# A block's retention scaled on POOL and turned by plain transposes, with the rounds of the layers ordered anew

## The edit

`turn_z` on TensorE added the bias and turned the sum in one go: products of `Gbi` and of `Z` with the identity, summed in the accumulator. Now POOL multiplies `Z` by the roots and adds `Gbi` (`group_norm`, which was one multiplication on VectorE without the bias), and `turn_z` makes two plain transposes of `Z`. The roots of the group norm are one POOL instruction of 16 columns in place of two of 8. The products `project` are split in two with waits of their own, the causal masks go in the order 2, 1, 0, 3, `add_retention` and `add_ffn` are parted from the statistics behind them, and the final additions are parted from `add_ffn` as `finish`. The calls of a round stand in a new order on all four engines. `PLAN` has other counts: the old one takes at most 6 pieces a round and has none left for the rounds 16 and 17; the new one takes 4 to 8 a round, and 5 and 4 in the last two.

Of the four functions `round` the diff shows the new calls; the old ones stand in the kernel above.

```diff
--- before.py
+++ after.py
...
 SLOTS = 8
+MASK_ORDER = [2, 1, 0, 3]
 PLAN = [
-    0, 1, 1, 1, 1, 1, 1, 0,
-] + 3 * [
-    1, 1, 0, 1, 1, 1, 1, 0,
-] + 13 * [
-    1, 1, 0, 1, 1, 1, 1, 0,
-] + [
-    1, 0, 0, 0, 0, 0, 0, 0,
-    0, 0, 0, 0, 0, 0, 0, 0,
+    0, 2, 2, 0, 1, 1, 0, 1,
+    1, 2, 1, 0, 0, 3, 0, 0,
+    0, 1, 2, 0, 0, 0, 1, 1,
+    2, 0, 0, 1, 1, 0, 2, 0,
+    1, 0, 0, 1, 0, 0, 2, 0,
+    0, 1, 1, 0, 0, 1, 1, 0,
+    0, 2, 1, 0, 0, 2, 0, 0,
+    2, 0, 0, 1, 1, 0, 1, 1,
+    0, 1, 0, 1, 1, 0, 0, 2,
+    0, 2, 1, 0, 1, 0, 0, 1,
+    0, 1, 0, 1, 0, 0, 1, 1,
+    0, 1, 0, 1, 0, 1, 1, 0,
+    1, 1, 1, 0, 0, 2, 0, 0,
+    1, 1, 1, 0, 0, 1, 1, 0,
+    0, 2, 1, 0, 0, 1, 0, 1,
+    1, 1, 0, 1, 0, 0, 0, 1,
+    1, 1, 1, 1, 1, 0, 1, 2,
+    0, 0, 1, 1, 0, 2, 0, 1,
+    0, 1, 1, 1, 1, 0, 0, 0,
 ]
...
         weighed = sem("weighed")
         var_read = sem("var_read")
         var_root = sem("var_root")
+        z_scaled = sem("z_scaled")
         z_ready = sem("z_ready")
         zT_ps = sem("zT_ps")
         zT_ready = sem("zT_ready")
...
         for e in range(1, EARLY):
             head += [("up0", e, 0), ("down0", e - 1, 0), ("up0", e, 1), ("down0", e - 1, 1)]
         head += [("down0", EARLY - 1, b) for b in range(NB)]
+        def masked(m, *groups):
+            return m * NR + max(MASK_ORDER.index(r) for r in groups) + 1
         DOWNS1 = NB * (E1 + 1)
...
                         pe.wait_ge(qh_copied, m)
                     transposes(QK_BANK, 0, xh, tiles(m % NA)).then_inc(into_ps, 1)
-                def project(m):
+                def project(m, dst, j):
                     l, s = m // NA, m % 2
+                    for k in range(2):
+                        last = mm(dst[:, k * T:(k + 1) * T], hT[:, (2 * s + k) * P:(2 * s + k + 1) * P],
+                                  wqkvg[:, l, j * T:(j + 1) * T], start=True, stop=True)
+                    return last
+                def project_qk(m):
+                    pe.wait_ge(into_copied, m + 1)
+                    project(m, QK_BANK, 0).then_inc(qk_ps, 1)
+                def project_vg(m):
                     pe.wait_ge(into_copied, m + 1)
                     if m:
-                        pe.wait_ge(att_ready, m * NR - 1)
-                    for j, (dst, done) in enumerate(((QK_BANK, qk_ps), (VG_BANK, vg_ps))):
-                        for k in range(2):
-                            last = mm(dst[:, k * T:(k + 1) * T], hT[:, (2 * s + k) * P:(2 * s + k + 1) * P],
-                                      wqkvg[:, l, j * T:(j + 1) * T], start=True, stop=True)
-                        last.then_inc(done, 1)
+                        pe.wait_ge(att_ready, masked(m - 1, 2))
+                    project(m, VG_BANK, 1).then_inc(vg_ps, 1)
                 def turn_qk(m):
                     s = m % 2
...
                 def retain(m, q):
                     s = m % 2
-                    pe.wait_ge(att_ready, m * NR + 2 * q + 2)
+                    pe.wait_ge(att_ready, masked(m, 2 * q, 2 * q + 1))
                     heads = range(4 * q, 4 * q + 4)
                     for k in range(2):
                         c = q * T + k * P
...
                 def turn_z(m):
                     s = m % 2
-                    pe.wait_ge(g_scaled, m + 1)
                     pe.wait_ge(z_ready, m + 1)
                     if m + 1 < LB:
-                        pe.wait_ge(att_ready, (m + 2) * NR)
-                    for src in (Gbi, Z):
-                        for j, k in enumerate(tiles(s)):
-                            last = mm(Z_BANK[:, j * P:(j + 1) * P], src[:, k], W["ident"][:, :], start=(src is Gbi and j == 0),
-                                      stop=(src is Z), skip_group_check=True)
-                    last.then_inc(zT_ps, 1)
+                        pe.wait_ge(att_ready, masked(m + 1, 3))
+                    transposes(Z_BANK, 0, Z, tiles(s)).then_inc(zT_ps, 1)
                 def out_project(m):
                     l = m // NA
...
                              [W["w21"][:, (2 * l + j) * P:(2 * l + j + 1) * P] for j in range(2)], range(2)).then_inc(w2_ps, 1)
                 def round(h):
...
                     if h == -1:
                         sum_rows(passes - 1, 1)
...
+                    if 0 <= h < LB:
                         scores(h)
...
+                    if 0 <= h + 1 < LB:
                         turn_into(h + 1)
                     fill(h, 0)
                     if h == -1:
                         spread(passes - 1, 1)
...
+                    fill(h, 1)
+                    if 0 <= h + 1 < LB:
+                        project_qk(h + 1)
+                        project_vg(h + 1)
+                    if 0 <= h < LB:
                         retain(h, 0)
...
+                    if 0 <= h - 2 < LB:
+                        turn_mid(h - 2)
+                    if 0 <= h < LB:
+                        retain(h, 1)
+                    fill(h, 2)
                     if h == -1:
                         attention_out(passes - 1, 1)
...
+                    if 0 <= h - 2 < LB:
+                        hidden(h - 2)
                     fill(h, 3)
...
+                    if 0 <= h < LB:
+                        turn_y(h)
+                    if 0 <= h - 1 < LB:
+                        turn_z(h - 1)
+                    if 0 <= h + 1 < LB:
+                        turn_qk(h + 1)
+                    if 0 <= h - 2 < LB:
                         last_product(h - 2)
...
                     fill(h, 4)
...
+                    if 0 <= h + 1 < LB:
                         state(h + 1)
+                    if 0 <= h - 1 < LB:
+                        out_project(h - 1)
                     fill(h, 5)
...
                     fill(h, 6)
                     fill(h, 7)
...
                     A(Hh, FFN_BANK[:, :].rearrange("p (j t) -> p j t", j=2), ACT.Gelu_apprx_tanh).then_inc(gelu_ready, 1)
                 def round(h):
...
+                    if 0 <= h + 1 < LB:
                         copy_into(h + 1)
                     fill(h, 0)
...
+                    fill(h, 1)
+                    if 0 <= h + 1 < LB:
+                        gates(h + 1)
+                    if 0 <= h - 2 < LB:
+                        copy_mid(h - 2)
+                    if 0 <= h + 1 < LB:
+                        values(h + 1)
+                    if 0 <= h < LB:
+                        retained(h)
+                    if 0 <= h - 2 < LB:
                         gelu(h - 2)
...
+                    if 0 <= h < LB:
+                        square(h)
+                    if 0 <= h - 1 < LB:
+                        copy_z(h - 1)
                     fill(h, 2)
...
+                    if 0 <= h + 1 < LB:
+                        copy_qk(h + 1)
                     fill(h, 3)
...
                     fill(h, 4)
...
                     fill(h, 5)
                     fill(h, 6)
                     fill(h, 7)
...
                     l, s = m // NA, m % 2
                     pool.wait_ge(g_ready, m + 1)
-                    if m >= 2:
-                        pool.wait_ge(zT_ps, m - 1)
                     k = slice(2 * s, 2 * s + 2)
                     for dst, name in ((Gsc, "gn_s"), (Gbi, "gn_b")):
                         row = W[name][:, l * P:(l + 1) * P].unsqueeze(1).to_broadcast([P, 2, P])
                         last = G.tensor_tensor(dst[:, k], Gs[:, k], row, ALU.mult)
                     last.then_inc(g_scaled, 1)
-                def group_roots(m, k):
+                def group_norm(m):
                     s = m % 2
-                    heads = slice(H1 * k, H1 * (k + 1))
+                    z, bias = (t[:, 2 * s:2 * s + 2].rearrange("p k (h d) -> p (k h) d", h=H1) for t in (Z, Gbi))
+                    pool.wait_ge(var_root, m + 1)
+                    pool.wait_ge(weighed, m + 1)
+                    G.tensor_tensor(z, z, rr[:, s].unsqueeze(2).to_broadcast([P, 2 * H1, DH1]), ALU.mult).then_inc(z_scaled, 1)
+                    pool.wait_ge(z_scaled, m + 1)
+                    G.tensor_tensor(z, z, bias, ALU.add).then_inc(z_ready, 1)
+                def roots_into(m):
+                    roots("into", m + NA)
+                def group_roots(m):
+                    s = m % 2
                     pool.wait_ge(var_read, m + 1)
-                    G.tensor_tensor(rr[:, s, heads], rv[:, s, heads], W["minus_half"][:, 0:H1], ALU.pow).then_inc(var_root, 1)
+                    G.tensor_tensor(rr[:, s], rv[:, s], W["minus_half"][:, 0:2 * H1], ALU.pow).then_inc(var_root, 1)
                 def round(h):
...
                     fill(h, 0)
+                    if 0 <= h - 1 < LB:
+                        group_norm(h - 1)
                     fill(h, 1)
...
+                    if 0 <= h - 2 < LB - NA:
+                        roots_into(h - 2)
                     fill(h, 2)
+                    fill(h, 3)
                     if h == -1:
                         between(passes - 1)
...
                     fill(h, 4)
...
```

(146 more changed lines are left out.)

## The program it belongs to

```python
def _retention(x, Wq, Wk, Wv, Wg, Wo, gn_s, gn_b, Dm, cos, sin):
    Q, K, V = (x @ Wq), (x @ Wk), (x @ Wv)          # 8 heads of 16
    Q = _rotate(Q, cos, sin)
    K = _rotate(K, cos, -sin)
    att = jnp.einsum('bnhd,bmhd->bhnm', Q, K) * Dm  # causal, decaying
    Y = jnp.einsum('bhnm,bmhd->bnhd', att, V)
    mu = Y.mean(-1, keepdims=True)
    var = Y.var(-1, keepdims=True)
    Y = (Y - mu) * jax.lax.rsqrt(var + EPS)
    Y = Y.reshape(B, S, D) * gn_s + gn_b
    G = jax.nn.swish(x @ Wg)
    return G * Y @ Wo
for i in range(4):
    Yr = _retention(_layer_norm(X, ...), Wq[i], ...) + X
    X = jax.nn.gelu(_layer_norm(Yr, ...) @ W1[i]) @ W2[i] + Yr

# beside it, of the same xn: top 2 of 8 experts, and a shared one
for e in range(8):
    out = out + comb[:, e:e + 1] * (jax.nn.silu(xf @ wg[e].T) * (xf @ wu[e].T) @ w_down[e].T)
```

## Baseline

| | |
|---|---|
| time, median of 3 runs | 491.44 us (491.01 to 493.91) |
| the profiled execution's own time | 493.58 us |
| its span, slowest core | 491.8 us (all cores 487.3 to 491.8) |
| TensorE (PE) busy | 416.6 us, 85% |
| VectorE (DVE) busy | 294.8 us, 60% |
| ScalarE (ACT) busy | 220.7 us, 45% |
| GpSimd (POOL) busy | 162.5 us, 33% |
| chain that ended last | PE 65%, DVE 16%, ACT 7%, POOL 4%, issue 4% |

### Its profile

How to read it: one execution, slowest core, us unless ns; L and a number is a source line. 1 busy time by engine, 2 the same in 40 slices (tenths; PEclk the granted TensorE clock), 3 DMA queues, 4 the chain that set the end, 5 groups by cost and what they waited for, 6 DMA issues and landing times.

```text
span 491.8 us, 8505 instructions; the slowest of 8 cores (487.3 to 491.8 us)
## 1 busy us (share of the span) xinstructions
PE 416.6 (85%) x3200; PEld 326.2 (66%) x3200; DVE 294.8 (60%) x874; ACT 220.7 (45%) x419; POOL 162.5 (33%) x197
## 2 busy tenths in 40 slices
PE   2599988977999889789898889888988898889863
PEld 2495655656756556567786678776876786778642
DVE  3335973255259812676676676777777767766622
ACT  3337535441263355243464546444654455546310
POOL 4206753011063220234323533354435234533330
PEclk9799999977999999889998999998998989999956
DMA  7990000000000000000000000000000000000000
GB/s 215 329 328 17 1 1 2 1 2 0 0 1 1 1 1 2 0 1 1 1 1 1 1 1 2 1 1 2 0 1 1 1 3 1 2 2 12 12 11 11
DMA packets 3768, 11.99 MB, mean 24 GB/s; under 512 B 272, under 2 KB 2576, under 8 KB 3472
## 3 DMA queue, kind: packets, MB, share of 16 engines
q1 hardware_dynamic: 3728, 11.45, 7.4%
HBM read 10.92 MB, written 0.52 MB: 23 GB/s over the span
## 4 chain that ended last, share of the span: by engine, by line
PE 65%; DVE 16%; ACT 7%; issue 4%; POOL 4%; DMA 2%; SPq 1%; POOLq 0%; DVEq 0%
PE bank L591 16%; PE bank L902 6%; PE bank L955 4%; PE bank L582 4%; PE bank L584 4%; PE bank L583 3%; PE bank L1006 3%; PE bank L981 3%; PE bank L741 3%; PE bank L958 3%; ACT Pr L1183 3%; DMA s_ffn<-w_ffn 2%; PE bank L578 2%; POOL ln_r_mid L1338 2%; PE bank L762 2%
## 5 line engine op out<-in xcount | busy, mean ns | idle before, releaser
L591 PE MATMUL bank<-s_ffn,hf 128*128 128x128 f32 x544 | 75.8, 285 | 9.7 <-DVE acc L1526 7.4
L591 PEld LDWEIGHTS bank<-s_ffn,hf 128*128 128x128 f32 x544 | 70.3, 199 | 15.9 <-issue 11.4
L1408 POOL TENSOR_TENSOR Km<-Km,s_attn 128x256 f32<-128x256 f32 x32 | 23.1, 742 | 108.8 <-PE bank L981 100.0
L1416 POOL TENSOR_TENSOR rr<-rv,s_start 128x8 f32<-128x8 f32 x32 | 51.7, 1634 | 1.6 <-DVE rv L1756 1.6
L1197 ACT ACTIVATE Km<-bank,s_attn 128x256 f32<-128x256 f32 x32 | 16.7, 562 | 66.3 <-PE bank L578 66.3
L1183 ACT ACTIVATE Pr<-bank 128x384 f32<-128x384 f32 x64 | 28.6, 497 | 37.7 <-PE bank L822 37.7
L1745 DVE TENSOR_TENSOR Pr<-bank,s_attn 128x512 f32<-128x512 f32 x64 | 39.7, 683 | 0.4 <-PE bank L942 0.4
L1084 ACT ACTIVATE hf<-bank 128x512 f32<-128x512 f32 x32 | 18.7, 596 | 46.6 <-PE bank L584 46.5
L1357 POOL TENSOR_TENSOR Kr<-Kg,s_attn 128x512 fp32r<-128x512 f32 x24 | 24.0, 1039 | 40.2 <-DVE Kg L1643 40.2
L1677 DVE TENSOR_REDUCE mx<-bank 128x2 f32<-128x512 f32 (+1 forms) x48 | 31.2, 684 | 2.9 <-PE bank L810 2.7
L1526 DVE SCALAR_TENSOR_TENSOR acc<-bank,comb,acc 128x128 f32<-128x128 f32 x64 | 19.4, 345 | 22.3 <-PE bank L591 22.3
(11 more groups left out here) (164 smaller groups left out, 954.5 us busy)
## 6 DMA issues: line engine op xcount, KB each, us to landing
s_attn<-w_attn SPq DMA_DIRECT2D x1, 3402.0 KB, 20.6
s_ffn<-w_ffn SPq DMA_DIRECT2D x1, 2944.0 KB, 30.7
s_ffn<-w_ffn SPq DMA_DIRECT2D x2, 768.0 KB, 10.0
s_attn<-w_attn SPq DMA_DIRECT2D x1, 583.5 KB, 9.4
s_late<-w_late SPq DMA_DIRECT2D x1, 528.0 KB, 21.6
x_in_xn<-x SPq DMA_DIRECT2D x2, 256.0 KB, 9.7
s_ffn<-w_ffn SPq DMA_DIRECT2D x2, 256.0 KB, 4.7
out<-Kg SPq DMA_DIRECT2D x4, 128.0 KB, 1.8
```

What stands on the lines that cost most here:

```text
L591: last = mm(dst[:, col + i * P:col + (i + 1) * P], lhs[j][:, k * P:(k + 1) * P], rhs_blocks[j], start=(j == 0), stop=(j == n - 1))
L1408: last = G.tensor_tensor(dst[:, k], Gs[:, k], row, ALU.mult)
L1416: G.tensor_tensor(rr[:, s, heads], rv[:, s, heads], W["minus_half"][:, 0:H1], ALU.pow).then_inc(var_root, 1)
```

## Timing with the edit

The kernel now needs 8.6% less time.

The changed kernel takes 450.09 us (median of 4 runs, 449.60 to 450.63) against 491.47 us before. The ratio is 0.9141, 95% interval 0.9107 to 0.9176: 8.6% less, some 42 us, where 12 us were forecast.

What follows compares the result with a forecast made beforehand. TensorE was taken to bound the rounds, busy 217.5 of 240 us. Gains of 9 us (products) and 4 us (pieces) made 13 us, less one for new waits: 479.5 us, range 470 to 489.

Steps and rivals of the forecast that it cites:

- the side: The whole kernel: faster by over 1%, given 0.78; within 1% 0.14, slower by over 1% 0.08.
- the two removals: TensorE's full stretch: cheaper retention turn, counted as 9 us, and nine expert pieces moved to the last rounds, some 7 us.
- one microsecond lost: TensorE's idle 22 us in the full stretch: the new order can win or lose some; one us off for new waits.
- The products: Retention turn on TensorE: two plain transposes for four products, 0.67 us less in 16 rounds, 10.7 us, counted as 9.
- Two new passes: POOL, over the block: near 0.74 us each, 1.5 us a round, off the path; VectorE gives up one of 0.42 us.
- The way to the other side: POOL's new root order and TensorE's waits on masked scores: 1.2 us a round, 19 us, 498 us; slower by over 1% 0.08.
- The pieces of expert work: TensorE: nine pieces held back for the last two rounds, some 7 us off the full stretch, net gain 4 us.
- the 3 us that the prediction gave back: Last two rounds: the held-back pieces delay the last block's chain by about 3 us, despite 14 us of TensorE idle there.

## Looking back

### Why the prediction was wrong

It had the side right and the two removals it counted were real, but its range, 470 to 489 us, ended 20 us above the time. All of the gain lies in the 15 rounds between the first and the last scores, 239.8 us before and 194.7 us after. In parts:

**The main cause, which the sum put at one microsecond lost.** The prediction said that TensorE bounds the rounds, since it is busy 217.5 of 240 us there, and netted all that the new order might win or lose of its idle time to one microsecond lost. This step failed: TensorE idles 22.5 us of the 15 rounds before and 2.5 us after. The rounds before were set by a loop that closes over the round's edge: the output product's sum with the retention, its statistics, their root on POOL and the middle normalisation stood last in VectorE's round, and TensorE's next round wanted the result right behind its scores. TensorE waited 24.2 us for it in 16 waits, by far its largest wait in the trace (16.4 us of it in the rounds, the rest in the tail), and 3.0 us after the change. With that stage alone moved half a round later, in the kernel before, the time fell by 14 us (ratio 0.9715, 0.9689 to 0.9742): in the rounds TensorE idled 11.2 us less and was busy 3.6 us less, at a granted clock of 1.00 in place of 0.97. With it put back in the changed kernel, the time rose from 450 to 524 us and the wait to 57.1 us; that is more than the edge cost before, because there the group's roots on POOL stand ahead of the middle root. The prediction didn't ask which wait ended last and where the diff puts it.

**The products.** Four products with the identity gave way to two transposes: 0.67 us less in each of 16 rounds, counted as 9 us. This change alone, with the scaling on POOL that it needs, took 12 us off (ratio 0.9760, 0.9725 to 0.9795). In the 15 rounds TensorE was busy 10.6 us less and the time fell by 8.4, so most but not all of it came through, as the prediction had discounted it; the tail, which it hadn't counted, gave 2.1 us more. The term held. The Trainium skill, in "TensorE: Matmul & The Clock Gate", Part 4: PE-mode transpose, gives about 275 ns for a bf16 transpose of 128x128 in a kernel's context; the trace has 273 ns for the record of one transpose, here of f32, while four in a row pass in 0.44 us.

**POOL.** Two new passes a round were put at 0.74 us each and off the path; they take 0.62 and 0.73 us, and with the scaling alone on POOL the kernel gained what the products are worth. Right. The way to the other side that the prediction named was that POOL's new order of roots holds the turn or the next normalisation back. It had the layer's roots ahead of the group's; in the diff that holds for the roots of the next layer's input, but the middle root now stands behind the group's 2.9 us. The danger is real: it shows in full once the middle turn is put back at the edge. The new order avoids it with the later turn.

**The pieces of expert work.** Nine were taken to leave the full stretch for the last two rounds, worth 7 us, with 3 us given back in the tail. The count was wrong: 16 left the 15 rounds, since the third round from the end takes 8 in place of 2 and the first round one more. Their TensorE time in the rounds is 11.8 us: with the stage moved and the plain transposes both in the kernel before, TensorE was busy 204.7 us of the rounds with the old counts and 193.0 us with the new ones. Whether that time is saved depends on the order. With the new counts alone in the old order the kernel was 13 us slower (ratio 1.0264); with both of these parts in, TensorE idled 10.3 us more in the rounds and nothing clear was won (0.9547 to 0.9507); in the new order, going back to the old counts cost 26 us. The price in the tail depends on it too: 15 more pieces made the tail of the slowest core 7.8 us longer in the old order, 3.9 us with both parts in, and 1.1 us in the new order (33.3 to 34.4 us). So the 3 us that the prediction gave back were too much for the changed kernel, and about right only with both parts in the old order.

**What makes up the 42 us.** By time: the stage moved half a round later and the plain transposes together give 22 us (ratio 0.9547, 0.9512 to 0.9582). The other 20 us come with neither the counts (24 us with the two parts) nor the new order with the old counts (16 us), but only with both: the order takes the waits out of the round, and the counts then take work out of it. By the 15 rounds, 45 us shorter: 20.0 us are idle time of TensorE, and 25.1 us are work. Of the work 10.6 us are the turn of the retention and 11.8 us the pieces, as read from the runs that changed only these; the remaining 3 us, an estimate by difference, would be the higher granted clock (0.97 to 0.99). Going back by one step from the changed kernel's 2.5 us of idle time, the new counts in the old order leave 22.3 us, where TensorE waits for the sum with the retention ahead of the scores (14.0 us); the old counts in the new order leave 17.9 us, where it waits for the expert work's product of gate and up (9.8 us). Which of the order's other moves are needed, and which of the slots, stays open; no run parted them.

### What to carry over

- An engine that is 90% busy in a software pipeline may still not set its pace. Look for the wait that recurs once a round at the same line, follow the chain behind it over the round's edge, and ask where the change puts that consumer; here it alone was worth 14 us.
- Work taken out of a round saves its time only if the round has no wait left that grows into the gap. Price filler work and order together, and expect a change of both to be worth more, or less, than its parts: the same counts were worth a loss of 13 us, nothing clear, and a gain of 26 us in three kernels.
- Work that fills a thin tail can be nearly free, but that is a matter of the order too: 15 more pieces lengthened the tail by 7.8, 3.9 and 1.1 us in the same three.

### What the runs showed of the hardware

- VectorE's middle normalisation of 128x128 took 344 ns before and 681 ns after, with the same shape and operands in on-chip memory; the like normalisation into `xh` stayed at 343. With the stage moved but POOL's order kept it took 340 ns. In the changed kernel it runs just as POOL scales the gates:

```profile
312.24 1.41 POOL L1426 TENSOR_TENSOR Km<-Km,s_attn 128x256 f32<-128x256 f32 x2
312.38 1.35 DVE L1520 TENSOR_SCALAR Km<-Km,mv_mid,ln_r_mid 128x128 f32<-128x128 f32 x2
313.61 0.62 POOL L1435 TENSOR_TENSOR Km<-Km,rr 128x256 f32<-128x256 f32 x1
313.65 0.68 DVE L1776 TENSOR_TENSOR Pr<-bank,s_attn 128x512 f32<-128x512 f32 x1
```

  The masks that follow, which read from the accumulator, stay at 0.68 us beside POOL's next pass, and POOL's own passes are no slower (729 ns, 743 before). The same kernel has a pair without any POOL work beside it, in the last round, and there the two take 344 ns each:

```profile
437.14 0.71 POOL L1359 TENSOR_TENSOR ln_r_mid<-ln_v_mid,s_start 128x2 f32<-128x2 f32 x1
437.96 0.60 DVE L1520 TENSOR_SCALAR Km<-Km,mv_mid,ln_r_mid 128x128 f32<-128x128 f32 x2
```

  So the slowing goes with POOL's multiplications beside it. POOL's power does not slow it: in the kernel before it ran beside the pair of every block step but the last, and these took 339 to 347 ns each:

```profile
243.93 3.23 POOL L1416 TENSOR_TENSOR rr<-rv,s_start 128x8 f32<-128x8 f32 x2
244.07 0.60 DVE L1489 TENSOR_SCALAR Km<-Km,mv_mid,ln_r_mid 128x128 f32<-128x128 f32 x2 [1.16 <-POOL ln_r_mid L1338]
```

  The Trainium skill, in "SBUF — State Buffer", SBUF: two separate sides, has VectorE and GpSimd take a shared pair of ports by an exclusive lock, for VectorE instructions in a two-port mode among others, held for the whole instruction while the other side blocks. The trace agrees beside the multiplications: two normalisations take 1.35 us in place of 0.69. It doesn't beside the power, whose 1634 ns held nothing up.
- The power of -0.5 on POOL goes by columns: 697 ns for 2, 1634 for 8, 2896 for 16. Between 8 and 16 that is (2896 - 1634) / 8 = 158 ns a column, so one instruction of 16 saves 0.37 us over two of 8, and no more.
- TensorE's idle time came with a lower granted clock, so it was paid for twice. With the middle normalisation put back in the changed kernel, the same products (1,719 and 1,720 records) between the first and the last scores took 216.7 us at a granted clock of 0.88, with 51.4 us idle between them; in the changed kernel they took 192.2 us at 0.99, with 2.5 us idle. How far the clock falls isn't set by the idle time alone: 22.3 us idle went with 0.99 in the run of both parts and the new counts, and 22.5 us with 0.97 in the kernel before.
